# Head-table sums and first scan loads inside the convolution stage, one quantisation pipeline, split output projections

### Which function is being tuned?

```python
# L0_attn_a: 16 heads of 128
o_g = o_n * (g * sigmoid(g))
return o_g.reshape(B, T, H * DV) @ Wo.T
# L0_ffn: ternary weights, groups of 64
w = w_fp32.astype(bfloat16); w_g = w.reshape(-1, 64)
scale = clip(mean(abs(w_g), -1, keepdims=True), 1e-8, None)
q = clip(round(w_g / scale), -1, 1)
w_hat = (q * scale).reshape(w.shape); return w + (w_hat - w)
# L0_attn_b: 24 heads
x = silu(conv(x) + conv_b)
xp = (x @ x_proj_w.T + x_proj_b).reshape(Bsz, L, H, 1 + 2 * S)
dt = xp[..., 0]; Bs = xp[..., 1:1 + S]; Cs = xp[..., 1 + S:]
A_decay = exp(clip(A_log, -2.3, -0.01) * softplus(dt))
# in the scan: pe = mean(((1 - a_t) * B_t * x_t.mean(-1)) ** 2)
#              alpha = clip(alpha_base + (1 - alpha_base) * relu(tanh(beta * pe / (surprise_ema + 1e-6))), .01, .999)
# L1_attn_b: 16 heads in 4 groups
ctx = probs @ v;  return ctx.reshape(b, sq, HEADS * KVC) @ w_dense
```

### What does the change do?

The head table's products run inside the convolution, one channel chunk behind the others; its softplus part runs at the head of the scan block, between the scan's first weight splits. The scan's constants and first weights are loaded during the convolution. In the scan, one weight split per head pair moves to the beginning of its round.

```diff
 def ssm_layer: (each half)
-            with Scope(nc, f"ssm{half}_tab") as f:
-                surprise_block(nc, g, a, f, xm, surprise, ab)
-            scan_block(nc, g, a, s, xm, surprise, ab, half)
+            scan_block(nc, g, a, s, xm, tab, half, weights)
 def conv_block: TensorE
+            def head_sums(c):
+                if c == 0:
+                    pe.wait_ge(wt_low, 1)
+                pe.wait_ge(low_done, c + 1)
+                for i in two:
+                    for w_part, x_part in ((0, 0), (0, 1), (1, 0)):
+                        last = nc.tensor.matmul(pt[i][:], wts[w_part][:, c, :], xm[x_part][:, c, i * NT:(i + 1) * NT],
+                                                start=(c + w_part + x_part == 0), stop=(c == CM - 1 and w_part == 1))
+                    if c == CM - 1:
+                        last.then_inc(tab_out, 1)
+            for c in range(CM + 3):
+                if c < CM:
+                    project(c)
+                if c >= 3:
+                    head_sums(c - 3)
 conv_block: SyncE
+                if c == 5:
+                    weights.load_constants(sp)
+                    weights.load_z_out(sp, 0)
+                    for k in range(KG):
+                        weights.load_group(sp, 0, k)
 scan_block: VectorE
-            dve.wait_ge(loaded, 5 * 16)
+            st.done(V.tensor_scalar(t1, dt, -1.0, None, ALU.mult))
+            V.tensor_tensor(t1, t1, dt, ALU.max).then_inc(asked, 1)
+            split_low(0, 0)
+            split_low(0, 1)
+            dve.wait_ge(exp_done, 2)
 ...
+            split_low(0, 2)
 ...
             st.done(V.tensor_scalar(ob[:], ob[:], rg[:], None, ALU.mult))
 ...
-            for k in range(KG):
-                split_low(0, k)
             def round_(n, p, tail, back, front, split, fresh):
+                if fresh:
+                    split_low(m // HB, 2)
                 if back:
 ...
-                if fresh:
-                    split_low(m // HB, 2)
```

```diff
 ternary_block:
-                    nc.gpsimd.tensor_tensor(hat[i][:], hat[i][:], sign[i][:], ALU.mult).then_inc(signed[i], 1)
+                    V.tensor_tensor(hat[i][:], hat[i][:], sign[i][:], ALU.mult).then_inc(hat_ready, 1)
-                        V.tensor_copy(wb[i][:], w32[i][:]).then_inc(cast[i], 1)
+                    F(wb[i][:], w32[r % 3][:], ACT.Copy).then_inc(cast, 1)
 build:
-                    ternary_block(nc, g, f"{layer}_quant_gu", a["L0_ffn_w_gate_up"], 4, H_FF // (2 * P), guT)
-                    ternary_block(nc, g, f"{layer}_quant_p", a["L0_ffn_w_proj"], D // P, 1, wpT)
-                        keep_block(nc, f"{layer}_keep", (guT, wpT), (gu_rows, wp_rows))
+                    ternary_block(nc, g, f"{layer}_quant", a["L0_ffn_w_gate_up"], a["L0_ffn_w_proj"], guT, wpT)
+                norm_block(nc, g, layer, make=reload if again else keep)
```

```diff
 attn_a_block: project_out
-                    pe.wait_ge(ogT_kept, n - 1)
+                    pe.wait_ge(ogT_low, n - 1)
-                            last = mm(Y[:, t * D:(t + 1) * D], ogT[:, u, t * P:(t + 1) * P], wo[:, h + u, :],
+                            for i, j in PARTS:
+                                last = mm(Y[:, t * D:(t + 1) * D], ogT[i][:, u * SEQ + t * P:u * SEQ + (t + 1) * P],
+                                          wos[j][:, pair % 2, u, :], ...
 VectorE, after the rope of q:
+                    V.tensor_tensor(ogT[1][:], Y[:], ogT[0][:], ALU.subtract).then_inc(ogT_low, 1)
 gqa_block: VectorE, in each round, four heads
+                    V.tensor_tensor(cT[h][1][:], M[h][:, 0:2, :].rearrange("p a c -> p (a c)"), cT[h][0][:],
+                                    ALU.subtract).then_inc(c_low[h], 1)
```

```diff
 norm_block: VectorE
+                    for t in range(POOL_TILES, TILES):
+                        V.tensor_scalar(g.x[:, t, :], g.x[:, t, :], ratio[:, t:t + 1], shift[:, t:t + 1],
+                                        ALU.mult, ALU.subtract).then_inc(added_late, 1)
 sum_block: SyncE
+                    for q in range(4):
+                        sp.wait_ge(summed, (q + 1) * (SUMS - 1))
+                        sp.dma_start(tiles[:, q * QT:(q + 1) * QT, :], g.x[:, q * QT:(q + 1) * QT, :]).then_inc(stored, 16)
 build:
-        with Scope(nc, "end") as e:
-                    sp.dma_start(out.rearrange("b (u p) d -> p (b u) d", p=P), g.x[:]).then_inc(stored, 16)
```

More of the change, by code:

```diff
@@ L260, in _ @@
                 if residual:
-                    st.mark(G.tensor_tensor(shift, mean, rstd, ALU.mult))
-                    st.done(G.tensor_scalar(ratio, rstd, 1.0, None, ALU.add))
-                    for t in range(TILES):
+                    G.tensor_tensor(shift, mean, rstd, ALU.mult).then_inc(kept_ready, 1)
+                    G.tensor_scalar(ratio, rstd, 1.0, None, ALU.add).then_inc(kept_ready, 1)
+                    pool.wait_ge(kept_ready, 2)
+                    for t in range(POOL_TILES):
                         pool.wait_ge(xr_ready, t + 1)
@@ L720, in step @@
                     mask_w2()
+                if late and (n - 1) % BATCH == 0:
+                    split_wo((n - 1) // BATCH)
                 if front:
@@ L747, in squares @@
                     wait(act, rstd_ready, r)
+                    wait(act, og_ready, r)
                     for u in two:
                         for t in range(TPB):
-                            last = F(sqo[:, u, t, :], O[:, u, t, :], ACT.Square, scale=DA ** -0.5, accum_out=oss[:, u, t:t + 1])
+                            last = F(on[:, u, t, :], O[:, u, t, :], ACT.Square, scale=DA ** -0.5, accum_out=oss[:, u, t:t + 1])
                     last.then_inc(oss_ready, 1)
@@ L887, in _ @@
             def _(sp):
[L888 to L892, removed]
+                for r, (source, u, _) in enumerate(whole):
+                    wait(sp, cast, r - 2)
+                    sp.dma_start(w32[r % 3][:].rearrange("p (u n) -> p u n", u=u), source).then_inc(loaded[r % 3], 16)
             @block.scalar
@@ L914, in _, with keep @@
[L914 to L923, removed]
-                    nc.gpsimd.tensor_tensor(hat[i][:], hat[i][:], sign[i][:], ALU.mult).then_inc(signed[i], 1)
+                def keep(r):
+                    _, u, to = whole[r]
+                    act.wait_ge(turned, r + 1)
+                    F(to, ps[r % 2][:].rearrange("p (u k n) -> p u k n", u=u, n=P), ACT.Copy).then_inc(stored, 1)
@@ new lines, in start @@
+                def start(r):
+                    i = r % 2
+                    act.wait_ge(loaded[r % 3], (r // 3 + 1) * 16)
+                    wait(act, quantised, r - 1)
+                    F(wb[i][:], w32[r % 3][:], ACT.Copy).then_inc(cast, 1)
+                    act.wait_ge(cast, r + 1)
+                    wait(act, hat_ready, r - 1)
+                    F(pos[i][:], wb[i][:], ACT.Abs).then_inc(abs_ready, 1)
+                    F(sign[i][:], wb[i][:], ACT.Sign).then_inc(sign_ready, 1)
@@ L926, in _ @@
+                start(0)
+                for r in range(groups):
+                    if r + 1 < groups:
+                        start(r + 1)
+                    act.wait_ge(quantised, r + 1)
+                    wait(act, turned, r - 1)
+                    F(w_out[r % 2][:], wq[r % 2][:], ACT.Copy).then_inc(out_ready, 1)
+                    if r >= 1:
+                        keep(r - 1)
+                keep(groups - 1)
+                act.wait_ge(stored, groups)
             @block.vector
@@ L929, in _ @@
                 V = nc.vector
[L930 to L935, removed]
-                        V.tensor_copy(wb[i][:], w32[i][:]).then_inc(cast[i], 1)
[L937 to L952, removed]
-                        V.tensor_tensor(grouped(hat[i]), grouped(hat[i]), spread(scl32[i]), ALU.mult).then_inc(hat_ready[i], 1)
@@ new lines, in _ @@
+                for r in range(groups):
+                    i = r % 2
+                    dve.wait_ge(abs_ready, r + 1)
+                    st.done(V.tensor_reduce(mag[i][:], grouped(pos[i]), AX.X, ALU.add))
+                    st.done(V.tensor_scalar(scl[i][:], mag[i][:], 1.0 / GROUP, 1e-8, ALU.mult, ALU.max))
+                    st.mark(V.tensor_scalar(scl32[i][:], scl[i][:], 1.0, None, ALU.mult))
+                    st.done(V.tensor_scalar(thr[i][:], scl[i][:], 0.5 + 2.0 ** -9, None, ALU.mult))
+                    st.done(V.tensor_tensor(grouped(hat[i]), grouped(pos[i]), spread(thr[i]), ALU.is_gt))
+                    st.done(V.tensor_tensor(grouped(hat[i]), grouped(hat[i]), spread(scl32[i]), ALU.mult))
+                    dve.wait_ge(sign_ready, r + 1)
+                    V.tensor_tensor(hat[i][:], hat[i][:], sign[i][:], ALU.mult).then_inc(hat_ready, 1)
+                    dve.wait_ge(hat_ready, r + 1)
+                    st.done(V.tensor_tensor(diff[i][:], hat[i][:], wb[i][:], ALU.subtract))
+                    wait(dve, out_ready, r - 1)
+                    V.tensor_tensor(wq[i][:], wb[i][:], diff[i][:], ALU.add).then_inc(quantised, 1)
```

(130 more changed lines are left out.)

348 lines of the change are left out of this document (151 added, 197 removed).

### Where does the old version spend its time?

The page is one execution under the profiler, slowest core; times in us unless marked ns, Lnnn a source line. Parts: engine busy times, 40 slices in busy tenths (PEclk is TensorE's granted clock), DMA queues, the critical chain, the costliest instruction groups (busy, mean ns, idle before and its releaser), DMA issues. The chain is left out here.

```text
span 4581.9 us, 74011 instructions
## 1 busy us (share of the span) xinstructions
PE 3882.0 (85%) x26062; PEld 3363.6 (73%) x26062; DVE 2571.9 (56%) x5668; ACT 1480.3 (32%) x4473; POOL 1083.6 (24%) x1710
## 2 busy tenths in 40 slices
PE   7999999993765999999499999986768589998685
PEld 5888888882634999997299999965645378887353
DVE  6777777774764555555655555573363344444632
ACT  3444444442542222222422222243212144443121
POOL 1111111101021333332033333313017500000175
PEclk9999999996887999999799999988889899998898
DMA  1000000000001000000010000000149700001497
GB/s 59 11 9 9 9 10 9 8 1 28 28 14 44 33 32 32 32 32 22 23 46 32 32 32 32 32 28 10 55 129 257 173 20 1 1 1 51 130 254 173
DMA packets 148533, 221.79 MB, mean 48 GB/s; under 512 B 25977, under 2 KB 102457, under 8 KB 147530
## 3 DMA queue, kind: packets, MB, share of 16 engines
q1 hardware_dynamic: 123434, 177.86, 12.1%
q0 software_dynamic: 24864, 40.91, 4.8%
HBM read 182.22 MB, written 36.50 MB: 48 GB/s over the span
## 5 line engine op out<-in xcount | busy, mean ns | idle before, releaser
L1564 PE MATMUL ssm_pBC<-ssm_x_inner_high,ssm_w_bc_high 128*128 128x256 f32 x2304 | 701.6, 305 | 38.1 <-DVE ssm_w_bc_low L1731 38.1
L1564 PE MATMUL ssm_pBC<-ssm_x_inner_high,ssm_w_bc_low 128*128 128x256 f32 x2304 | 644.5, 280 | 0.0
L1564 PE MATMUL ssm_pBC<-ssm_x_inner_low,ssm_w_bc_high 128*128 128x256 f32 x2304 | 644.2, 280 | 0.0
L1564 PEld LDWEIGHTS ssm_pBC<-ssm_x_inner_high,ssm_w_bc_high 128*128 128x128 f32 x2304 | 435.7, 189 | 40.9 <-issue 38.3
L1564 PEld LDWEIGHTS ssm_pBC<-ssm_x_inner_low,ssm_w_bc_high 128*128 128x128 f32 x2304 | 436.9, 190 | 2.4
L1564 PEld LDWEIGHTS ssm_pBC<-ssm_x_inner_high,ssm_w_bc_low 128*128 128x128 f32 x2304 | 434.1, 188 | 0.0
L2350 POOL DMA_INDIRECT x_rows<-moe_exp_out,moe_token_of_slot x128 | 203.1, 1586 | 74.0 <-issue 37.6
L839 POOL TENSOR_TENSOR attn_a_oss_eps<-attn_a_oss,attn_a_eps_o 128x4 f32<-128x4 f32 x64 | 12.7, 198 | 872.2 <-ACT attn_a_sqo L750 872.2
L2341 POOL DMA_INDIRECT moe_exp_xe<-xn_rows,moe_token_of_slot x128 | 133.4, 1042 | 271.1 <-issue 148.0
L303 POOL TENSOR_TENSOR ssm_carrier<-all_ones 128x1 f32<-128x1 f32 x96 | 39.2, 409 | 659.2 <-PE ssm_pG L1587 659.2
L1705 ACT ACTIVATE ssm_BC<-ssm_pBC,ssm_bc_bias_now 128x256 f32<-128x256 f32 x96 | 45.4, 473 | 431.3 <-PE ssm_pBC L1564 431.3
(11 more groups left out here) (519 smaller groups left out, 11750.6 us busy)
## 6 DMA issues: line engine op xcount, KB each, us to landing
moe_w<-in_w13T SPq DMA_DIRECT2D x128, 352.0 KB, 4.1
ssm_w_bc<-in_xw_bc SPq DMA_DIRECT2D x78, 512.0 KB, 4.8
moe_w<-in_w2T SPq DMA_DIRECT2D x128, 192.0 KB, 4.9
attn_a_w_stage<-in_w_qkvg SPq DMA_DIRECT2D x56, 128.0 KB, 2.2
xn_rows<-moe_first_xn SPq DMA_DIRECT2D x2, 2560.0 KB, 9.6
x_rows<-moe_route_zero_rows SPq DMA_DIRECT2D x2, 2176.0 KB, 8.7
x_rows<-all_x SPq DMA_DIRECT2D x2, 2048.0 KB, 8.5
all_x<-x_rows SPq DMA_DIRECT2D x8, 512.0 KB, 7.0
```

Source lines behind the costliest of these rows:

```text
L1564: last = mm(pBC[q][:, h, :], ws[w_part][:, k, h, :], xm[x_part][:, k, ds((m % HB) * SEQ, SEQ)], start=(k + h + w_part + x_part == 0), stop ...
```

### What were the times without the change?

| what | before |
|---|---|
| median of three runs | 4585.17 us (4583.56 to 4591.77) |
| profiled execution: time, span | 4583.6 us, 4581.9 us |
| TensorE matmul busy | 3882.0 us (85%) |
| VectorE busy | 2571.9 us (56%) |
| ScalarE busy | 1480.3 us (32%) |
| GpSimd busy | 1083.6 us (24%) |
| granted TensorE clock, mean | 0.934 |

### What was predicted before the run?

The change was taken to act mostly at seams where all engines wait for loads and short operations; 70 us (head table), 25 (quantisation) and 10 (store, residual) sum to 105 us saved, about 4480 us, between 4448 and 4515.

### What happened to the run time?

Run time went down by 3.6%.

The changed kernel takes 4420.44 us (median of four runs, 4419.23 to 4422.55) against 4585.35 us before: a ratio of 0.9638, 95% interval 0.9622 to 0.9655, so 165 us are saved. The two profiled executions differ by 161 us (spans of 4581.9 and 4420.8).

A forecast was written before the change was run, and what follows sets the result against it.

The forecast's parts named there:

- Head table: Seam between convolution and scan: 35 us saved for each half, 70 us in all; VectorE pays about 3 us in the convolution.
- Quantisation: Quantisation stage: loses the second start, most of the store's seam and a 2.2 us GpSimd wait per group; 25 us saved.
- second start: In the quantisation, a start that the change removes, put at 8.9 us.
- The result's store in quarters and the shared residual: Storing the result in quarters and sharing the residual were put at 10 us saved together.
- Moving the scan's split: Scan: moving the weight split was counted as neutral.
- The split projections: Counted as nothing: softmax, mask and reciprocal follow from an earlier product, so a shorter projection leaves a wait.
- splitting the weights: Splitting the weights costs about 5 us, and the grouped attention gives about that back.
- The way to the other side: New subtractions lie on the rounds' chain, about 90 us, with half the seams' gain: 4625 us; slower given 0.02.

### Why was the prediction wrong in size?

The main cause of the measured outcome is that the head table's sums and the scan's first loads moved out of a seam in which TensorE and VectorE waited and into the convolution: done alone on the kernel before, this part saved 73 of the 165 us (ratio 0.9843, interval 0.9827 to 0.9859). That was forecast, at 70 us. The direction and the main cause were right; the sum was too small because three terms that were put at little or nothing turned out at 14 to 23 us each: the shared residual, the place of the scan's split, and the grouped attention's projection. Each of the three figures is sure to about 10 us, and the 73 to about 7.

- **Head table: 35 us for each half, "70 us in all".** From the convolution's first product to the scan's first, 63.6 us were saved. The wait for the table's coefficients went as foreseen, and 7.2 us remained between the convolution's last split and the scan's first instead of the estimated 10. The convolution itself, though, became 9.4 and 7.7 us longer in the two halves, not 3: the price was reckoned in VectorE's own work, and the larger part, 6.8 us of waits, came through TensorE, whose table products push back the next chunk's projection, so that ScalarE and then VectorE wait. A faster pace of ordinary scan rounds (14.10 instead of 14.25 us) made up for it; the run with this part alone has it too. The forecast did not have that pace, so that the total came near 70 us is in part luck.
- **Quantisation: "I count 25 us".** It was 29.8. The second start (8.9) and the seam (9.7 of the 11 counted) came about as forecast; in each of six groups 1.5 us was saved and not 1.0, because the bf16 cast of 0.69 us also leaves VectorE, which the sum left out.
- **"The result's store in quarters and the shared residual I put at 10 us together".** Mis-sized. The last expert stage with the store gave 4.5 us, but the residual alone is worth 22.5: with it left wholly to GpSimd the changed kernel took 4444.47 us. The step that failed was to put a lump in place of rows. GpSimd's row before is 16 tiles in 19.57 us, of which six take it 7.8 us while VectorE does ten in 4.3. This stands at two seams where the next stage waits, and each became 11.6 us shorter: the description of the change names only the state-space layer's norm, but the same block is the small attention's norm too.
- **"Moving the scan's split I count as neutral".** Mis-sized: the move is worth 14 us (12.2 in the traces of the two scans). The split's 1.22 us on VectorE is the same at either place; what differs is what runs beside it. At the old place it ran beside GpSimd's second power, which took 2.04 us instead of 1.01, and that power lies on the chain to the round's alpha, for which TensorE waited 1.01 us. With the split put back into the changed kernel, 2.00 us stands there again and the kernel takes 4434.14 us. About half of the wait stays with the move, since the split now delays VectorE's copy of the sums of squares. The Trainium skill, "SBUF — State Buffer", section "SBUF: two separate sides", says that VectorE and GpSimd share one port pair as an exclusive lock, which a VectorE instruction with two SBUF inputs takes against a GpSimd instruction that reads SBUF, and that the other blocks meanwhile. The trace agrees: the split reads two SBUF tiles, and the power is longer by 1.0 us beside it.
- **"The split projections I count as nothing", with about 5 us spent on splitting the weights and as much given back by the grouped attention.** In the first attention the nothing held: ordinary rounds became 0.05 to 0.09 us shorter than 15.13, and the weight split's round 0.4 longer. The stage is 5.1 us longer in the profiled execution, but kernels with the same attention differ by 3 to 4 us there, so a cost is not shown. In the grouped attention it did not hold: with the f32 product put back, the changed kernel took 18.8 us longer. The argument that a shorter projection only leaves a wait does not carry over, since there TensorE is busy for 297.8 of 300 us (297.9 in the kernel before, where it could have been read) and the round shrinks by what its products shrink, 14.96 to 14.38 us.
- **The way to the other side**, that the new subtractions lie on the rounds' chain, did not come: in the first attention they hold TensorE up for 2.8 us in 64 rounds, and in the grouped attention, where VectorE is busy for 177 of 300 us, it had idle time for them.

Added up, the parts measured alone are 73 (table and loads), 14 (split), 22.5 (residual) and 18.8 (projection), 128 us; from the traces come 29.8 for the quantisation and 4.5 for the last expert stage with the store, together about 163 of 165. With some 10 us of doubt on each measured part, that the sum closes so well is in part luck. The first expert stage, whose code is unchanged, is 6.1 us shorter in the profiled execution, and 2.0 to 6.1 in the traces of the five kernels that differ from the full change by one part at most; with the table's part alone it is not (381.9 us, before 382.3). Its cause was not found. Why ordinary scan rounds run 0.15 us faster was not settled either. How much of the table part is the sums' place under the convolution and how much their weights' early loading was not tried apart.

### What carries over to other kernels?

A seam where every engine waits gives back what is taken out of it, less what the moved work costs where it lands (here 41 us out of the seam and 9 into the convolution), so each of its instructions deserves a row and not a lump: sharing 16 small GpSimd tiles at a norm's end gave 11.6 us, more than storing the result in quarters (4.5). A move that changes no engine's work is not neutral if it changes what runs beside a short GpSimd instruction on the critical chain. Before a shorter matrix product is called worthless, read TensorE's busy share in that very loop: at 99% its saving arrived here. Work moved into another stage is priced on the engine that paces that stage and on those that feed it.

### What did the runs show of the hardware?

- A power on 128x4 elements takes GpSimd 1.01 us, and 2.00 to 2.09 us when it starts beside a VectorE subtraction of two 128x1024 tiles of 1.22 us. Another small GpSimd instruction, the 128x1 carrier, is caught in the same way by the splits that stayed in place: 1.18 to 1.22 us instead of 0.19 after the change, and 1.07 to 1.13 before.
- The multiply-subtract of a 128x256 f32 tile costs GpSimd 1.22 us (19.57 for 16) and VectorE 0.43 (4.30 for 10).
- At a granted clock of 1.00, the projection of three heads takes 2.24 us as 18 f32r products and 2.59 us in f32: three products in place of one, for 14% less time. The first key and value product behind the f32 projection is followed by the next after 0.30 us, behind the split projection after 0.12 us, so that f32 also costs a little in what follows it.
